# Low parts of the second layer's weights moved between slots, a register load moved, two zero products taken out

## The edit

Parts are numbered 0 to 15 over the two matrices of layer 1. VectorE cuts part 6 (not 4) in slot 4, and in slot 5 the wide quarter 2 of W_IN (parts 4 and 5) in place of parts 5 and 6. The wide quarter 7 (parts 14 and 15), cut at the end of slot 7, is split: part 14 stays at the end of slot 7, now behind x's piece of the slot, and part 15 goes into slot 8, behind its two scans (`gate_input`) and ahead of `sum_parts(1, 0)`. ScalarE loads the register with layer 1's UNSCALE behind the rounding of slot 7 instead of ahead of it. TensorE multiplies two zero products fewer ahead of the mean of x's first peak, and the count that VectorE waits for (`warmed`) is lowered to match.

```diff
-CUTS = {2: (0,), 3: (2,), 4: (4,), 5: (5, 6), 6: (10,)}
-CUTS_BETWEEN = {6: 8, 7: 12}
-WIDE_CUTS = {7: 7}
+CUTS = {2: (0,), 3: (2,), 4: (6,), 6: (10,)}
+WIDE_CUTS = {5: 2}
+CUTS_BETWEEN = {6: 8, 7: 12, 8: 15}
+CUTS_LAST = {7: 14}
 POOL_CUTS = {2: 1, 3: 3, 4: 7, 5: 9, 6: 11, 7: 13}
...
         def cuts_by_dve(which):
-            between = sum(n // CUT_PIECES == which for n in CUTS_BETWEEN.values())
+            between = sum(n // CUT_PIECES == which for n in (*CUTS_BETWEEN.values(), *CUTS_LAST.values()))
...
             pe.wait_ge(root_made[IN0], 1)
-            keep_warm(2)
             send_first_x_peak()
...
                 if at == TAKE1:
                     load_x_scale(1, 0)
-                if at == SECOND_FROM + 2:
-                    load_unscale(1, 0)
                 for n in second_pieces(ROUNDS, at):
...
                 if at + 1 in POOL_CUTS:
                     scale_for_pool(POOL_CUTS[at + 1])
+                if at == SECOND_FROM + 2:
+                    load_unscale(1, 0)
...
-            dve.wait_ge(warmed, 14)
+            dve.wait_ge(warmed, 13)
...
                 cut_second(at)
                 for piece in pieces_of(at):
                     cut_piece(*piece)
+                if at in CUTS_LAST:
+                    which, n = divmod(CUTS_LAST[at], CUT_PIECES)
+                    cut_w(1, which, n, second_scale(which), CUT_PIECES)
```

## The program it belongs to

```python
# x (128, 128, 512), cond (128, 512)
def L0(h, z, W, b, alpha):      # W (512, 1024) = Wh | Wz
    def step(h, z_t):
        gate = sigmoid(h @ Wh.T + z_t @ Wz.T + b)
        h_new = tanh(h * (1.0 - alpha) + gate * z_t)
        return (h_new, h_new)
    ...
def L1(x, h0, Wx, Wh, b):
    def step(h, xw_t):          # xw = x @ Wx + b
        h_new = tanh(xw_t + h @ Wh)
        return (h_new, h_new)
    ...
x = x + L0(cond, x, ...)
x = x + L1(x, cond, ...)
```

## Where the time went without the edit

| what | us |
|---|---|
| time, median of 3 runs (lowest to highest) | 347.3 (346.87 to 347.52) |
| time of the profiled execution | 346.54 |
| its span, slowest core (all cores) | 344.8 (342.7 to 344.8) |
| TensorE busy, of the span | 334.3 (97%) |
| VectorE busy | 262.0 (76%) |
| ScalarE busy | 248.1 (72%) |
| GpSimd busy | 121.2 (35%) |
| chain that ended last, share of TensorE | 89% |

### Its profile

How to read it: one execution, slowest core, us unless ns; L and a number is a source line. 1 busy time by engine, 2 the same in 40 slices (tenths; PEclk the granted TensorE clock), 3 DMA queues, 4 the chain that set the end, 5 groups by cost and what they waited for, 6 DMA issues and landing times.

```text
span 344.8 us, 23481 instructions; the slowest of 8 cores (342.7 to 344.8 us)
## 1 busy us (share of the span) xinstructions
PE 334.3 (97%) x10140; PEld 313.7 (91%) x10140; DVE 262.0 (76%) x1295; ACT 248.1 (72%) x1172; POOL 121.2 (35%) x336
## 2 busy tenths in 40 slices
PE   7898989999999999999999999999999999999996
PEld 4557779999999999999999999999999999998884
DVE  3677889998889777777777777777777777677765
ACT  3247877777777777777777777777777777777742
POOL 2003533333443433443433443333343333344311
PEclk9999999999999999999999999999999999999999
DMA  7995000000101000000100000100000010001010
GB/s 164 341 288 191 4 2 5 8 34 5 34 4 38 4 34 6 34 6 6 35 4 34 8 34 4 37 5 34 4 35 8 4 35 6 35 4 35 4 35 32
DMA packets 5431, 14.12 MB, mean 41 GB/s; under 512 B 720, under 2 KB 976, under 8 KB 5328
## 3 DMA queue, kind: packets, MB, share of 16 engines
q1 hardware_dynamic: 5328, 12.62, 11.3%
HBM read 8.43 MB, written 4.19 MB: 37 GB/s over the span
## 4 chain that ended last, share of the span: by engine, by line
PE 89%; DVE 5%; ACT 3%; issue 1%; DMA 1%; DVEq 0%; ACTq 0%
PE acc L452 31%; PE acc L442 27%; PE acc L422 15%; PE acc L424 8%; PE acc L418 2%; PE acc L624 1%; DVE w_lo_in L880 1%; PE gate L346 1%; ACT h L713 1%; DMA small_in<-small 1%; DVE arg L940 1%; DVE z L927 1%; PE acc L346 1%; PE gate L390 1%; PE acc L366 0%
## 5 line engine op out<-in xcount | busy, mean ns | idle before, releaser
L927 DVE TENSOR_REDUCE z<-acc 128x32 f32<-128x64 f32 (+1 forms) x389 | 94.6, 244 | 65.2 <-PE acc L452 44.0
L422 PE MATMUL acc<-x_parts,w_hi_in 128*128 128x128 f16 (+1 forms) x752 | 112.0, 236 | 0.1
L442 PE MATMUL acc<-h_parts,w_in 128*128 128x16 f16 x2816 | 111.1, 169 | 0.6 <-ACT h_parts L752 0.6
L452 PE MATMUL acc<-h_parts,w_in 128*128 128x32 f16 x2816 | 108.5, 176 | 0.2
L1082 POOL TENSOR_TENSOR x_leaked<-h,leak 128x64 f32<-128x64 f32 x127 | 42.8, 337 | 173.8 <-DVE h_parts L948 173.8
L424 PE MATMUL acc<-x_parts,w_lo_in 128*128 128x64 f16 (+1 forms) x752 | 102.6, 201 | 0.0
L442 PEld LDWEIGHTS acc<-h_parts,w_in 128*128 128x128 f16 x2816 | 93.4, 96 | 4.7 <-DVE h_parts L956 1.9
L452 PEld LDWEIGHTS acc<-h_parts,w_in 128*128 128x128 f16 x2816 | 90.5, 96 | 0.6 <-DVE h_parts L948 0.3
L713 ACT ACTIVATE h<-arg 128x32 f32<-128x32 f32 x256 | 58.2, 232 | 17.9 <-DVE arg L940 1.8
L422 PEld LDWEIGHTS acc<-x_parts,w_hi_in 128*128 128x128 f16 x752 | 67.8, 97 | 2.2 <-issue 0.3
L709 ACT ACTIVATE gate<-z 128x32 f32<-128x32 f32 x256 | 51.0, 201 | 24.3 <-DVE z L927 4.6
(11 more groups left out here) (112 smaller groups left out, 315.0 us busy)
## 6 DMA issues: line engine op xcount, KB each, us to landing
out<-outs SPq DMA_DIRECT2D x15, 256.0 KB, 2.3
x_in<-x SPq DMA_DIRECT2D x5, 512.0 KB, 18.0
w_rec<-wh SPq DMA_DIRECT2D x4, 512.0 KB, 12.3
x_in<-x SPq DMA_DIRECT2D x6, 256.0 KB, 10.6
w_in<-wz SPq DMA_DIRECT2D x2, 512.0 KB, 6.5
w_in<-wx SPq DMA_DIRECT2D x2, 512.0 KB, 11.2
out<-outs SPq DMA_DIRECT2D x1, 192.0 KB, 1.8
out<-outs SPq DMA_DIRECT2D x1, 64.0 KB, 1.5
```

Source lines behind the costliest of these rows:

```text
L422: nc.tensor.matmul(acc, w_hi[layer][W_IN][:, k, cols], x_parts[:, :, :, k, :], start=False, stop=False, skip_group_check=True)
L442: mm = nc.tensor.matmul(acc[:, 0, at, :], w_rec(layer, step, 1)[:, k, g * P:(g + 1) * P], h_parts[layer][:, k, 0, :], start=first and step ...
L452: mm = nc.tensor.matmul(acc[:, :, at, :], w_rec(layer, step, 0)[:, k, g * P:(g + 1) * P], h_parts[layer][:, k, :, :], start=False, stop=k ...
L927: nc.vector.tensor_reduce(z[layer][:, of(ks), :], acc(chunk), AXIS.X, ALU.add).then_inc(z_made[layer], 1)
```

## Forecast, written ahead of the run

From slot 9 TensorE has almost no idle time, so slot 9's start sets the end; before it VectorE and ScalarE pace the chain. 0.8 - 0.22 - 0.13 = +0.45 us takes 347.3 to 347.7 us, range 346.8 to 348.4.

## Timing with the edit

New time over old: 1.0025, so close to no change.

The changed kernel took 347.65 us (median of 20, 347.13 to 349.37) against 346.94 us for the kernel before (median of 20): ratio 1.0025, 95% interval 1.0016 to 1.0035, so 0.6 to 1.2 us slower (the medians differ by 0.7 us). The forecast was 0.45 us slower, 347.7 us. In a few runs, before the change and after it, one die's cores ran at a lower clock and the time was over 1% longer; those runs are left out of all ratios, means and counts here.

The account below looks back on a forecast made before the run.

Parts of the forecast that it names:

- The wait: Slot 8: layer 1's first product, held for part 15, starts at 48.95 us, not 48.12, making slot 9 about 0.8 us later.
- The step that failed: From slot 9 to the end: nothing behind slot 9 absorbs its delay of about 0.8 us.
- Two zero products fewer ahead of the mean of x: Ahead of the first mean of x: VectorE's 0.69 us idle wait for TensorE shortens by only about 0.22 us.
- One wide part for two in slot 5: Slot 5, on the chain: one wide low part (about 0.75 us) replaces two narrow ones (0.91 us), saving about 0.13 us.
- The register load behind the rounding, x's cut inside the wait and a half part: Slot 7: these bring slot 8's sums, gate and scans about 0.7 us earlier.

Follow-up runs that it names:

- the change again: The changed kernel itself, unaltered, timed again on one chip beside the kernel before: ratio 1.0024 (1.0012 to 1.0036), mean span +1.00 us.

## Looking back

### Why the prediction was right in direction and short by half

The change made the kernel slower, by 0.25% (interval 0.16% to 0.35%) or 0.9 us, where 0.45 us was forecast; a slowdown of over 0.2% had been given 32%, and a change within 0.2% either way 50%; the interval reaches into both. That the 347.7 us forecast lies beside the 347.65 us measured is luck: it was counted from 347.3 us, the median of three runs of the kernel before, and over 20 runs that median was 346.94 us.

**The main cause.** The last low part of layer 1's recurrent weights (part 15) was moved behind the scans of slot 8 in VectorE's order, and TensorE's first layer-1 product waits for it. That product waited 1.21 us instead of 0.17, and the time from the scans to layer 1's first sum rose from 0.39 to 1.91 us on every core. With this split alone put into the kernel before, the ratio was 1.0056 (mean of the cores' spans +1.60 us). With the split undone and all other edits kept, it was 0.9992 (-0.30 us).

**The wait was forecast, and its net size was right.** The prediction said that the product would end last, that the input products behind it and VectorE's order (layer 1's sum ahead of the cut of layer 0's state) would pass the delay on to slot 9, and that with the gains this makes +0.45 us. Only the second way did so: counted from each core's peak of x, slot 9's low products, which follow the input products, started at 30.96 us against 30.92 before, its high products, which need that cut, at 31.79 us against 31.34, 0.45 us later. The stages up to the cut in slot 8 gave +0.5 us, and with five zero products in the wait, which left the wait as long and kept the clock full, the mean span was 0.50 us over the kernel before.

**The step that failed** is the last one, that the delay of slot 9 passes to the end as it is: a term was missing. The prediction checked that nothing behind slot 9 would absorb the delay, and never asked what 1.2 us of idle time does to TensorE's clock. In the two profiled executions of the change the clock fell from 1.00 to 0.50 on 12 of 16 cores at 48.6 to 51 us, for 3.4 us on ten of them and 6.8 us on two. At half clock a slot took 3.08 us instead of 2.42 (half of 6.16 and of 4.83): on the slowest core the sums of layer 0 stood at 50.85, 53.94 and 57.01 us, on a core at full clock at 49.10, 51.52 and 53.93 us. Over all cores that is the other 0.5 us: the stage from slot 8's cut of layer 0's state to the end took 295.53 us in the mean against 295.01 before. The change measured +1.00 us in mean span with the clock low on 69 of 88 cores, and the same kernel with zeros in the wait +0.50 us with it low on 12 of 96. By the ratio these two were 1.0024 (1.0012 to 1.0036) and 1.0006 (0.9993 to 1.0018). An earlier kernel with the zeros ahead of the input product had +0.60 us in mean span and a full clock behind the wait too, but a ratio of 1.0027 (1.0012 to 1.0042); its mean time lay 0.9 us over the kernel before with a standard error of 0.2 us, so the time of the slowest core alone would not have settled half a microsecond.

The Trainium skill, "TensorE: Matmul & The Clock Gate", Part 1, says that "the default state is throttled, and activity releases the throttle". The runs agree in direction: on the slowest core the clock stood at 0.50 after a stretch in which TensorE was busy 2.79 of 4 us, and behind the same wait filled with zeros it stayed at 1.00 on all eight cores. But four of the 16 cores with the unfilled wait kept 1.00 too.

**The gains ahead of slot 8 added up as forecast, but not one by one.**

- Two zero products fewer ahead of the mean of x: forecast 0.22 us. The peak to its field went from 0.84 to 0.63 us on six cores, 0.21 us. Two cores had 0.63 us before already, so the mean gain was 0.16 us.
- One wide part for two in slot 5: forecast 0.13 us, though the two durations it named (0.91 and 0.75 us) differ by 0.16; measured 0.33 us (scans of slot 5 to those of slot 6, 2.98 to 2.65 us). The part itself was 0.16 us shorter, and the cut of x behind it took 0.38 us instead of 0.54. It now started 0.20 us ahead of GpSimd's sum of x (41.20 against 41.40 us) and not 0.24 us behind its start (41.75 against 41.51 us); that this is the reason is read from the start times and was not tested.
- The register load behind the rounding, x's cut inside the wait and a half part: forecast 0.7 us, measured 0.53 us (scans of slot 7 to those of slot 8, 3.34 to 2.81 us). The half part took 0.69 us, not the 0.46 us it takes elsewhere; it now started together with a sum on GpSimd (46.38 and 46.34 us).

The two misses cancelled: 0.83 us forecast, 0.87 us measured.

### What to carry to other kernels

Where an engine works in program order, a piece moved out of a busy slot must not land between the last free moment and its only reader: find the wait that will end last after the move, and follow it through the orders of all engines. When a change opens a wait of TensorE (here one of 1.2 us), add a term for its clock, or fill the wait with products that nobody reads. A small move of work shifts VectorE against GpSimd, and the same operation then took a fifth to a half more here (0.75 and 0.91 us, 0.38 and 0.54, 0.46 and 0.69), so a duration from the old place need not hold at the new one.

### What the runs showed of the hardware that had not been expected

A wait of 1.2 us, and 0.4 us more soon after, was enough for TensorE's clock to fall to half on 12 of the 16 profiled cores of the change. It was not so on every core: in the first profiled execution cores 0 and 2 kept 1.000 with the same wait. With the wait filled or gone, none of 32 profiled cores had this fall (the kernel before, the two kernels with zeros, the split undone).

A low mean clock has a second source, which all kernels may share: the kernel before had one on 50 of 360 cores in the runs beside the experiments. None of its eight profiled cores was among them, but of the 40 profiled cores of the five comparisons (the change again, the two kernels with zeros, the split undone, the split alone) eight were low from 30 to 38 us, in slots 2 to 4, which the split does not touch, and two from 12 to 16 us. So of the change's 196 low cores in 248 some are of this kind. On the one such core of the kernel with zeros ahead of the input product the field to the scale row took 1.1 us more (21.65 us, others 20.5 to 20.7 us). Its stretches:

```profile
30.00:34.00 4.00, 3.66 (x64) 2.72 (x61) 2.25 (x12) 3.09 (x12) 2.21 (x5) 0.76 0.55 208
34.00:38.00 4.00, 4.00 (x70) 3.63 (x69) 2.86 (x14) 2.80 (x12) 1.86 (x4) 0.82 0.04 10
```

VectorE's cuts, which read more than one operand from SBUF, took longer beside a GpSimd sum, the more the longer they overlapped. The GpSimd timeline of the slowest core after the change:

```profile
46.04 0.33 POOL L1085 TENSOR_TENSOR x_leaked<-h,leak 128x64 f32<-128x64 f32 x1 [1.13 <-DVE h_parts L948]
46.34 0.46 POOL L1124 TENSOR_TENSOR x<-x_in,h 128x128 f32<-128x128 f32 x1
```

Part 14 started at 46.38 us, 0.42 us before this sum's recorded end at 46.80, and took 0.23 us more than elsewhere. In the kernel with the split undone the wide part started 0.36 us before the sum's end and took 0.16 us more; in the kernel before the wide part started 0.14 us before it (47.31 against 47.45 us) and took its 0.75 us; with the split alone the half part started 0.19 us before the end and took 0.48 us. So in these four cases the excess was about the overlap less 0.2 us, and none where the overlap was shorter; no run varied the overlap alone. The Trainium skill, "SBUF — State Buffer", "Who interferes with whom" and "SBUF: two separate sides", says that VectorE operations with two SBUF inputs and GpSimd operations that read SBUF share a port pair as an exclusive lock, held for the whole instruction by the one that starts first. The direction agrees; the excess is 0.2 us short of the recorded overlap here, and spans on GpSimd are rough.
